# Softmax sums kept as one row per head: a shorter reciprocal, extra small matmuls, and another order of the normalisation

### What does this kernel compute?

```python
logits = jnp.einsum('bqhd,bkhd->bhqk', qh, kh) * scale      # layer 0, causal
attn = jax.nn.softmax(logits, axis=-1)
out = jnp.einsum('bhqk,bkhd->bqhd', attn, vh).reshape(B, Tq, D)
return out @ Wo + bo
...
x = x + jnp.tanh(g_xattn[0]) * _L0_xattn_ref(_layernorm(x, axis=-1), ctx_1024, ctx_1024, ...)
x = x + jnp.tanh(g_ffn[0]) * _L0_ffn_ref(_layernorm(x, axis=-1), ...)
x = x + jnp.tanh(g_xattn[1]) * _L1_xattn_ref(_layernorm(x, axis=-1), ctx_1024, ctx_1024, ..., mask_BxS_ik0)
x = x + jnp.tanh(g_ffn[1]) * _L1_ffn_ref(_layernorm(x, axis=-1), ...)
```

### Which lines change?

The ones matrix becomes a pattern that puts the sum of head (i, c) on row 32i + c of 128 columns. VectorE inverts these 128 columns (`invert`). Eight small matmuls (`spread_sums`) copy each inverse to its head's 16 rows, in columns 256 to 511 of bank 4. ScalarE copies the head outputs, times the gate, from PSUM to `oT` (`heads_copy`), and VectorE multiplies `oT` by the spread inverses (`divide`). `heads_copy` stands ahead of `values` in ScalarE's order; `divide` stands behind the first moments in VectorE's, and `spread_sums` behind the value projection in TensorE's.

```diff
+            def heads_copy(L, t):
+                n = t.plus(T * L)
+                need(act, pe_pv, n.v + 1)
+                need(act, pe_o, n.v)
+                act.activation(oT, bank[4][:, 0:D], ACT.Copy, scale=tgate[:, L:L + 1]).then_inc(or_ok, 1)
...
                     if inside(t, 1):
                         keys(L, t.plus(1))
+                    if inside(t, -1):
+                        heads_copy(L, t.plus(-1))
                     if inside(t, 0):
                         values(L, t)
...
+            def invert(L, t):
+                n = t.plus(T * L)
+                need(dve, or_ok, n.v + 1)
+                need(dve, pe_rs, n.v)
+                dve.reciprocal(rsum, bank[4][:, D:D + P]).then_inc(rs_ok, 1)
+
             def divide(L, t):
                 n = t.plus(T * L)
-                need(dve, pe_pv, n.v + 1)
-                dve.reciprocal(rsum, bank[4][:, D:2 * D]).then_inc(rs_ok, 1)
-                need(dve, rs_ok, n.v + 1)
-                need(dve, pe_o, n.v)
-                dve.scalar_tensor_tensor(out=oT, in0=bank[4][:, 0:D], scalar=tgate[:, L:L + 1], in1=rsum, op0=ALU.mult,
-                                         op1=ALU.mult).then_inc(o_ok, 1)
+                need(dve, pe_rs, n.v + 1)
+                dve.tensor_tensor(oT, bank[4][:, D:2 * D], oT, ALU.mult).then_inc(o_ok, 1)
...
                     if inside(t, -1):
-                        divide(L, t.plus(-1))
+                        invert(L, t.plus(-1))
                     if L and inside(t, 1):
                         queries(t.plus(1))
                     if L and inside(t, 2):
                         combine(0, t.plus(2))
                     if inside(t, 2):
                         moments(0, L, t.plus(2), loaded(t.plus(2)))
+                    if inside(t, -1):
+                        divide(L, t.plus(-1))
                     if inside(t, -2):
                         moments(1, L, t.plus(-2), (x_ok, t.plus(T * L - 2).v + 1))
...
                 for c in range(GH):
                     m, a = c // 2, c % 2
-                    for part_ in range(2):
-                        out_cols = slice(part_ * D + m * P, part_ * D + (m + 1) * P)
-                        for i in range(4):
-                            w = vpad[t.par][:, (m * GH + i) * VB:(m * GH + i + 1) * VB] if part_ == 0 else onesv
-                            mm = pe.matmul(bank[4][strip(i), out_cols], w[:, a * HD:a * HD + 32], probT[i][:, c * P:(c + 1) * P],
-                                           start=(c == 0 and part_ == 0), stop=(a == 1), skip_group_check=True)
+                    for i in range(4):
+                        w = vpad[t.par][:, (m * GH + i) * VB:(m * GH + i + 1) * VB]
+                        pe.matmul(bank[4][strip(i), m * P:(m + 1) * P], w[:, a * HD:a * HD + 32], probT[i][:, c * P:(c + 1) * P],
+                                  start=(c == 0), stop=(a == 1), skip_group_check=True)
+                    for i in range(4):
+                        mm = pe.matmul(bank[4][strip(i), D:D + P], every4[:, GH - 1 - c:GH + 31 - c], probT[i][:, c * P:(c + 1) * P],
+                                       start=False, stop=(c == GH - 1), skip_group_check=True)
                 mm.then_inc(pe_pv, 1)
+
+            def spread_sums(L, t):
+                for m in range(KT):
+                    for i in range(4):
+                        mm = pe.matmul(bank[4][strip(i), D + m * P:D + (m + 1) * P], spread[strip(i), m * 32:(m + 1) * 32], rsum[strip(i), :],
+                                       start=(m == 0), stop=True, skip_group_check=True)
+                mm.then_inc(pe_rs, 1)
...
                         less_max(L, t)
+                    if inside(t, -1):
+                        need(pe, rs_ok, t.plus(T * L).v)
                     if inside(t, 1):
                         proj_v(L, t.plus(1))
+                    if inside(t, -1):
+                        spread_sums(L, t.plus(-1))
                     if inside(t, 2):
                         proj_k(L, t.plus(2))
```

More of the change, by code:

```diff
@@ L195, in build @@
         wat = sb("wat", [P, 4, KT, D])
-        cf = sb("cf", [P, 224 + VB])
+        cf = sb("cf", [P, 218 + 64 + 35])
         cb = sb("cb", [P, CB * P], BF16)
@@ L201, in build @@
         gates = sb("gates", [P, 4])
-        tgate = sb("tgate", [P, 4])
+        tgate = gates
         mhalf = sb("mhalf", [P, 1])
@@ L226, in build @@
         parity = cf[:, 128:130]
[L227 to L230, removed]
+        rev = (cf[:, 130:146], cf[:, 146:154])
+        starts = cf[:, 154:202]
+        region = cf[:, 202:218]
+        spread, every4 = cf[:, 218:282], cf[:, 282:317]
         identb, onesb, earlier = (cb[:, i * P:(i + 1) * P] for i in range(3))
@@ L255, in build @@
         oT = part(KT * P)
-        rsum = part(D)
+        rsum = part(P)
         rowmax = part(H).rearrange("p (i c) -> p i c", i=4)
@@ L344, in build @@
         pe_e, exp_ok, pe_pv = sem("pe_e"), sem("exp_ok"), sem("pe_pv")
-        rs_ok, o_ok, pe_o, x_ok = (sem(s) for s in ("rs_ok", "o_ok", "pe_o", "x_ok"))
+        rs_ok, pe_rs, or_ok, o_ok, pe_o, x_ok = (sem(s) for s in ("rs_ok", "pe_rs", "or_ok", "o_ok", "pe_o", "x_ok"))
         hi_ok, lo_ok = sem2("hi_ok"), sem2("lo_ok")
@@ L1586, in laid_out @@
     p, q = np.arange(P)[:, None], np.arange(P)[None, :]
-    f["cf"] = c(np.concatenate([np.eye(P), p // HD % 2 == np.arange(8)[None, :], np.broadcast_to(16 - np.arange(16), (P, 16)),
+    f["cf"] = c(np.concatenate([np.eye(P), p // HD % 2 == np.arange(2)[None, :], np.broadcast_to(16 - np.arange(16), (P, 16)),
                                 np.broadcast_to(8 - np.arange(8), (P, 8)), np.broadcast_to(128 * np.arange(48), (P, 48)),
                                 np.broadcast_to(REGION * np.arange(16), (P, 16)),
-                                np.broadcast_to(np.arange(VB) // HD != 1, (P, VB))],
+                                p % 32 == np.arange(64)[None, :] // HD,
+                                np.broadcast_to(np.arange(35) % GH == GH - 1, (P, 35))],
                                1).astype(np.float32))
```

### What did one profiled run look like?

One profiled execution on the slowest core, in us unless ns is written; L12 is line 12 of the kernel. 1 busy time (PEld: TensorE's weight loads), 2 busy tenths in 40 slices (PEclk: granted clock), 3 DMA queues, 4 the chain that ended last, 5 costly groups with the idle time before them and its releaser, 6 DMA issues.

```text
span 964.8 us, 28876 instructions
## 1 busy us (share of the span) xinstructions
PE 747.0 (77%) x10036; PEld 615.5 (64%) x10049; DVE 597.9 (62%) x1567; ACT 385.5 (40%) x905; POOL 332.1 (34%) x371
## 2 busy tenths in 40 slices
PE   7999889896359898787878877751699999999600
PEld 4776667664248787465666656531599999999600
DVE  4668777686465567467887977875445445444332
ACT  2444544442223665054434343432354454454200
POOL 0124443434620122355555756555100000000174
PEclk8999999898579999899997888975799999999955
DMA  4242122121330465323332334211411111110143
GB/s 142 68 144 67 55 77 79 57 65 45 120 109 22 150 188 164 96 77 125 119 120 80 126 98 134 85 58 65 138 51 50 43 48 49 43 54 23 39 140 116
DMA packets 50612, 85.11 MB, mean 88 GB/s; under 512 B 7920, under 2 KB 37744, under 8 KB 50288
## 3 DMA queue, kind: packets, MB, share of 16 engines
q1 hardware_dynamic: 40304, 55.34, 18.5%
q0 software_dynamic: 9664, 28.32, 8.9%
q10 hardware_dynamic: 576, 0.52, 0.2%
HBM read 55.84 MB, written 28.31 MB: 87 GB/s over the span
## 4 chain that ended last, share of the span: by engine, by line
PE 44%; DVE 18%; issue 16%; POOL 12%; DMA 7%; ACT 1%; SPq 1%; DVEq 1%; POOLq 0%; ACTq 0%
PE bank L1438 13%; PE bank L1463 12%; POOL arena L511 4%; POOL xg L536 3%; DVE work L801 3%; DVE work L820 3%; PE bank L1221 2%; PE bank L1426 2%; PE bank L1291 2%; DVE x L858 2%; PE bank L1403 2%; POOL rstd L504 2%; PE bank L1186 1%; POOL work L519 1%; DMA xg<-work,slot_pair 1%
## 5 line engine op out<-in xcount | busy, mean ns | idle before, releaser
L1438 PE MATMUL bank<-work,arena 128*128 128x128 bf16 x2496 | 198.7, 220 | 0.0
L1463 PE MATMUL bank<-arena,work 128*128 x1104 | 178.2, 273 | 2.4 <-DVE work L1133 1.2
L1438 PEld LDWEIGHTS bank<-work,arena 128*128 x2496 | 167.1, 99 | 6.1
L543 POOL DMA_DIRECT2D y<-work x44 | 31.6, 718 | 312.1 <-DVE work L1120 218.0
L504 POOL TENSOR_TENSOR rstd<-vareps,mhalf 128x1 f32<-128x1 f32 x64 | 37.6, 588 | 253.2 <-DVE vareps L784 253.2
L801 DVE TENSOR_REDUCE work<-bank 128x4 f32<-128x512 f32 x128 | 79.4, 682 | 38.6 <-PE bank L1228 23.8
L1463 PEld LDWEIGHTS bank<-arena,work 128*128 128x128 bf16 x1104 | 92.8, 98 | 8.0 <-issue 3.0
L511 POOL TENSOR_TENSOR arena<-work,arena 128x384 bf16<-128x384 f32 (+3 forms) x64 | 97.6, 1533 | 0.7
L661 ACT ACTIVATE arena<-work 128x384 bf16<-128x384 f32 (+3 forms) x64 | 50.9, 795 | 110.6 <-DMA work<-in_slab 110.6
L751 ACT ACTIVATE work<-bank,b 128x128 f32<-128x128 f32 x160 | 45.7, 369 | 110.9 <-PE bank L1438 110.9
L1154 DVE TENSOR_TENSOR work<-work 128x1024 bf16<-128x1024 f32 x40 | 49.0, 1225 | 62.3 <-ACT work L757 62.3
(11 more groups left out here) (155 smaller groups left out, 1522.5 us busy)
## 6 DMA issues: line engine op xcount, KB each, us to landing
work<-in_slab SPq DMA_DIRECT2D x32, 512.0 KB, 3.9
work<-xg SPq DMA_DIRECT2D x88, 128.0 KB, 2.1
y<-work POOLq DMA_DIRECT2D x44, 256.0 KB, 2.5
work<-in_slab SPq DMA_DIRECT2D x32, 192.0 KB, 2.4
xg<-zeros SPq DMA_DIRECT2D x36, 128.0 KB, 2.5
work<-in_ctxT SPq DMA_DIRECT2D x32, 128.0 KB
x<-in_x SPq DMA_DIRECT2D x16, 128.0 KB, 2.7
wat<-in_wat SPq DMA_DIRECT2D x8, 256.0 KB, 4.7
```

Source lines behind the costliest of these rows:

```text
L1438: i = pe.matmul(to, column(w, c, e, most, P), v, start=(k == 0 and q == 0), stop=(k == KT - 1 and q == 2))
L1463: i = pe.matmul(bank[6 + j.par][:, 0:D], a, column(w, c, e, most, D), start=(k == 0 and q == 0), stop=(k == nk - 1 and q == 2))
```

### How long did it take before?

| What | us |
|---|---|
| time, median of 3 (lowest, highest) | 969.77 (960.47, 981.97) |
| the profiled execution: its time | 966.48 |
| the profiled execution: its span | 964.8 |
| TensorE busy with matmuls, whole span | 747.0 |
| VectorE busy, whole span | 597.9 |
| ScalarE busy, whole span | 385.5 |
| VectorE busy in the 60 us from 60 to 120 (layer 0, attention) | 47.19 |
| TensorE busy in the same 60 us | 53.68 |
| weighing of one tile (L1271, 64 records) in the chain of waits, at 67.51 | 1.89 |
| reciprocal of 128x256 (L820), mean of 32 | 1.749 |

### Faster or slower?

The kernel now needs 9.1% more time.

| What | before | after |
|---|---|---|
| median of 10 runs, us (lowest, highest) | 971.05 (960.47, 981.97) | 1056.29 (1048.24, 1064.16) |
| ratio, with its 95% interval | 1 | 1.0913 (1.0859 to 1.0966) |
| span of the profiled execution, us | 964.8 | 1056.3 |
| VectorE busy, us | 597.9 | 576.5 |
| TensorE busy with matmuls, us | 747.0 | 792.8 |

The kernel is 85 us slower. VectorE has 21 us less to do, as meant. The start of the output projection's last matmul marks each iteration (L1292 before, L1312 after). In layer 0 its first and last starts are 40.6 and 243.7 us before, 39.9 and 302.9 after. In layer 1 they are 429.9 and 652.4 before, 498.5 and 743.2 after.

A forecast was written before the change was run, and what follows sets the result against it. The prediction took VectorE's order between reciprocal and normalisation, which TensorE's transpositions await, to set the pace. Layer 0's 45 us plus layer 1's 15 made 60, less 10 for transfer waits: 1018 us, 985 to 1045 in 8 of 10 cases.

The forecast's parts named there:

- the product would wait for the spread matmuls: Layer 0, odd iterations: spread matmuls stand behind the value projection, so the product ends near 114.9, 4.2 us later.
- The value copy behind the head copy: ScalarE, before the query projection: the value copy follows the head copy, two copies of 0.41 us, about 0.9 us.
- The gain from the shorter reciprocal: VectorE: the change halves a reciprocal of 1.75 us, saving some 0.9 us a tile.
- 941 us if the spread matmuls came early enough everywhere: Rival: VectorE's wait vanishes, leaving 32 times 0.9 us gained; chance of faster by over 2% was 0.07.
- 2.6 us for even and 3.3 for odd iterations: Layer 0's attention: second moments slip 3.3 us; even iterations' 0.7 us slack leaves 2.6; 45 us over 15 iterations.
- odd iterations would slip by 3.3 us and even ones gain 0.8: Layer 1's attention: odd iterations slip as in layer 0, even ones combine first and gain; mean 1 us, 15 in all.
- The deduction: Off the 60 us sum: 10 us for waits on transfers that hide some of the delay.

### Why was the prediction right in its direction and too small in its size?

**The main cause.** The kernel became 85 us slower because eight small matmuls, whose result VectorE needs next, stood behind the value projection in TensorE's order. These matmuls spread the inverses of the softmax sums to the rows of their heads. With them alone moved ahead of the turned scores (the scores' second, transposed computation, which stands before the value projection) the kernel took 969.2 us, against 1056.3 as it was and 973.6 before. The prediction said that: the product would wait for the spread matmuls, behind the value projection, and so come 4.2 us later. By the timelines it came 4.26 us later, counted from the first reduction of the scores (9.44 us against 5.18). Nearly every iteration of layer 0 shows the same. So the mechanism was right; the size was not, because of the steps told below.

**The value copy behind the head copy: right.** ScalarE's copy of the values now stands behind its copy of the head outputs, and TensorE's query projection waits for it. The prediction took 0.9 us a tile for that wait. It was 0.96 us in the iteration shown, and 27.8 us over 32 tiles. With the value copy put first the kernel took 1040.0 us, 16 less.

**The gain from the shorter reciprocal: right in kind, a little large.** The prediction gave some 0.9 us a tile, and 941 us if the spread matmuls came early enough everywhere. The reciprocal fell from 1749 to 955 ns, 0.79 us. On the kernel before, inverting half the columns (the inverses of half the heads are left out, and no work is added) gave 952.2 us. The changed kernel with its spread matmuls early took 969.2 us, and 954.4 with the value copy put first as well. In the changed kernel as it was the gain only made VectorE wait sooner.

**Layer 0, the step that failed: matmuls priced at the full clock.** The prediction had 2.6 us for even and 3.3 for odd iterations, 45 us in all (eight even and seven odd ones give 43.9); the stage grew by 59.9 us, 3.6 an even and 4.4 an odd iteration. While the clock was full it held: the last output-projection matmuls of the first four iterations started at 39.9, 54.9, 70.3 and 85.6 us, against 40.6, 52.0, 65.2 and 77.0 before, 3.1 us more an iteration (45.7 less 36.3, over three).

The next, to 106.9 us, grew by 8.4 us (21.3 against 12.9). Most of that came before any matmul ran slowly: the late normalisation of two tiles fell on a GpSimd instruction of 3.09 us and took 4.03 us, where the same two operations took 0.73 before, so TensorE waited 5.45 us for its rows instead of 0.91. The prediction had no term for this, 3.3 us, once in the stage. Behind that wait the output projection took 2.05 instead of 1.11 us. From 106.9 to 257.3 us eight iterations took 150.4 us, against 116.7 for the same eight before (89.9 to 206.6): 4.2 us more each. The prediction counted TensorE's longer idle time as a wait only, and kept every matmul behind it at its old length. But the score matmuls went from 1.15 to 2.09 us, and over the whole kernel score and output-projection matmuls together were busy 104.2 us (51.4 and 52.8) instead of 83.1 (39.9 and 43.2), 21 us more, in groups that stand on the path from one iteration to the next. With the waits filled by matmuls of zeros the granted clock over most of the stage rose from 0.88 to 0.99, and the score matmuls were back at 1.15 us. The stage then took 16.8 us less, 43.1 more than before the change, which is about the size that the prediction gave it. The kernel took 1041.2 us, 15 less though it did more, and though its first output projection came 6.5 us later. The two levels are 1.2 and 2.4 GHz; a group that takes 2.09 us where it took 1.15 ran most of its time at the lower one.

The Trainium skill, "TensorE: Matmul & The Clock Gate", section "What's actually happening", puts it as "the default state is throttled, and activity releases the throttle", and its section "HAM oscillation — how this bites in real kernels" tells of a loop that waits for a transfer in each tile and loses the clock anew in every one. By that, the trace agrees, though the waits here are for VectorE: 0.88 with the waits empty, 0.99 with them filled.

**Layer 1: the even iterations didn't gain.** The prediction had 15 us, since odd iterations would slip by 3.3 us and even ones gain 0.8. The stage grew by 22.2 us. The signs were right in its middle: single odd iterations grew by 3.1, 4.4 and 4.1 us (those from 603.8 to 623.7 us, 638.4 to 659.0 and 674.6 to 697.4), and even ones between them changed by -0.3 and -1.3 us. But over the stage the seven odd iterations grew by 17.4 us, 2.5 each, and the eight even ones by 4.8, 0.6 each, instead of gaining. All of that lies in one of them: the iteration from 697.4 to 713.1 us took 15.8 us against 11.0 before, with the product waiting 2.73 us and TensorE 2.82 us for the normalised rows instead of 0.97. Little of the stage's growth can be put down to the clock: with TensorE's waits filled with matmuls of zeros it rose there from 0.86 to 0.93, and the stage was only 1.8 us shorter, though what the added matmuls cost there isn't separated.

**The deduction didn't come true, and a stretch was missed.** The prediction took 10 us off its sum of 60 for waits on transfers that would hide some of the delay. Both stages grew by more than their terms, and the wait of VectorE's combine for its gathered rows was 30.4 us (27.6 before), so nothing on record shows a part hidden. And the stretch between the last output projection of layer 0 and the first of layer 1, for which the sum had no term, grew from 186.2 to 195.6 us. With the spread matmuls early it was 187.6 us, so most of this, too, came from their place. In it a normalisation fell on a GpSimd instruction again (5.00 us at 491.22, beside one of 4.20 us at 491.86), and TensorE waited 4.90 us for it, where it waited 0.39 before at the same place.

**The range.** The forecast was 1018 us with 985 to 1045, and the time was 1056. By the spans, which grew by 91.5 us where the forecast had 50, the missing 41.5 us are 14.9 in layer 0, 7.2 in layer 1, 9.4 between the layers and the 10 deducted. The largest is layer 0's, and it went away when matmuls of zeros in TensorE's waits kept the clock up. A run of the kernel before with its product merely held back until the value projection's end took 1014.9 us. What is open is how the other 41 us divide. Value copy 16, clock 15 and spread matmuls at 0.64 us a tile overlap, since each also lengthens TensorE's idle time, and the clock had a share in the first part too: it was 0.90 from 50 to 270 us of that run.

### What carries over to other kernels?

When a step is moved from one engine to a chain over three, ask for each hop where the consumer's instruction stands in that engine's order, not how long it takes: with the same eight matmuls the kernel took 1056 us in one place and 969 in another. A copy that must wait is put behind those that need not. When TensorE's waits grow in a loop, price the matmuls that follow at the lower clock as well, from rows of the same trace where they ran slowly. And when an instruction slips, look at what the other engines run at its new place: here a normalisation slid onto a long GpSimd instruction.

### What was not expected of the hardware?

Twice a VectorE instruction that began beside GpSimd's 3.1 us one (L579) ran for as long as that one did. Before the change it was a step on 128x32 values that otherwise takes 0.19 us; it took 3.06 (88.49 to 91.55, GpSimd to 91.51). After, it was the normalisation of a 128x256 tile, otherwise 0.41 us; with a second one behind it, it took 4.03 us (99.74 to 103.77, GpSimd to 102.71). But four reductions that read PSUM (L809) took their usual 2.48 us beside a GpSimd instruction of 4.22 us (at 528.04 and 527.20 after). No run moved these instructions apart.

Adding 518 records of matmuls of zeros made the kernel faster, 1041.2 instead of 1056.3 us, because the granted clock stayed up (0.99 instead of 0.88 in layer 0's attention).

The reciprocal takes 794 ns for 128 more columns (1749 less 955), 6.2 ns a column, while the multiplication of 256 columns takes 424 ns in all. The Trainium skill, "VectorE: DVE Perf Modes", section "First, the fixed hardware budget", has the reciprocal run iterative divide operations with a repeat count of 8. By that, the trace agrees in kind: columns of a reciprocal are dear, and halving them was a sound aim.
